# Four output banks from pair 2 on, and another order of the products behind the branch

**Trace summary.** How to read it: one execution, slowest core, us unless ns; L and a number is a source line. 1 busy time by engine, 2 the same in 40 slices (tenths; PEclk the granted TensorE clock), 3 DMA queues, 4 the chain that set the end, 5 groups by cost and what they waited for, 6 DMA issues and landing times.

```text
span 101.0 us, 2224 instructions
## 1 busy us (share of the span) xinstructions
PE 87.4 (87%) x850; PEld 40.8 (40%) x851; DVE 69.1 (68%) x221; ACT 32.2 (32%) x79; POOL 27.3 (27%) x56
## 2 busy tenths in 40 slices
PE   4998999999999999999998969999999669998000
PEld 1442244333233496776485215357533222343000
DVE  0085377969979969889999983788773528889300
ACT  5420000004154249900202986824504342220000
POOL 6666000005400002980000000792543172050000
PEclk9999999999999999999999999999999999999975
DMA  1599999999999700000000000403976457998970
GB/s 39 177 390 308 316 420 419 403 406 411 409 415 404 265 3 0 6 0 0 0 0 6 0 3 6 193 21 138 378 278 251 198 218 281 406 403 330 395 259 24
DMA packets 7674, 21.65 MB, mean 214 GB/s; under 512 B 907, under 2 KB 1611, under 8 KB 7627
## 3 DMA queue, kind: packets, MB, share of 16 engines
q1 hardware_dynamic: 7660, 21.47, 55.3%
HBM read 12.03 MB, written 9.44 MB: 213 GB/s over the span
## 4 chain that ended last, share of the span: by engine, by line
PE 61%; DVE 26%; issue 3%; ACT 1%; DVEq 1%; POOL 1%; POOLq 0%
PE ps L1260 15%; PE ps L1151 8%; PE ps L1081 7%; PE ps L1114 6%; PE ps L1239 5%; DVE x L956 5%; PE ps L638 3%; PE ps L594 3%; PE ps L1274 2%; PE ps L1223 2%; PE ps L1161 2%; PE ps L1170 2%; DVE uh L610 2%; DVE junk L602 2%; DVE mm L546 1%
## 5 line engine op out<-in xcount | busy, mean ns | idle before, releaser
L956 DVE TENSOR_TENSOR x<-ps,x 128x512 f32<-128x512 f32 x28 | 17.9, 685 | 9.1 <-PE ps L1260 9.0
L1260 PE MATMUL ps<-wst,uu 64*128 64x512 f32 x64 | 19.1, 634 | 0.9 <-DVE x L956 0.9
L1081 PE MATMUL ps<-x,pcs 128*64 128x512 f32 x64 | 16.8, 614 | 0.3 <-DVE ul L616 0.3
L354 POOL TENSOR_TENSOR sc<-sc,zb 128x256 f32<-128x256 f32 x8 | 5.6, 736 | 18.6 <-ACT sc L426 18.6
L1260 PEld LDWEIGHTS ps<-wst,uu 64*128 64x128 f32 x64 | 6.2, 185 | 8.2 <-issue 6.2
L441 ACT ACTIVATE wst<-ps 128x256 f32<-128x256 f32 x16 | 5.3, 382 | 8.1 <-PE ps L1239 8.1
L364 POOL TENSOR_TENSOR xc<-xc,tmpc 128x512 f32<-128x512 f32 x4 | 5.1, 1268 | 8.0 <-ACT tmpc L455 8.0
L638 PE MATMUL ps<-idle 128*128 128x512 bf16 x18 | 5.9, 466 | 1.5 <-POOL idle L287 1.4
L341 POOL TENSOR_TENSOR r<-mid,upm 128x512 f32<-128x512 f32 x2 | 2.5, 1268 | 15.8 <-DVE mid L845 13.4
L360 POOL TENSOR_TENSOR x<-x,tmp 128x512 f32<-128x512 f32 x4 | 5.1, 1272 | 6.0 <-ACT tmp L448 6.0
L397 ACT ACTIVATE zb<-mid 32x512 f32<-32x512 f32 x2 | 1.3, 628 | 17.1 <-DVE mid L845 17.1
(11 more groups left out here) (156 smaller groups left out, 145.2 us busy)
## 6 DMA issues: line engine op xcount, KB each, us to landing
x<-xb SPq DMA_DIRECT2D x16, 512.0 KB, 8.5
out<-x SPq DMA_DIRECT2D x15, 512.0 KB, 3.1
wq<-wd SPq DMA_DIRECT2D x4, 512.0 KB, 5.4
xc<-xb SPq DMA_DIRECT2D x4, 256.0 KB, 9.3
out<-xc SPq DMA_DIRECT2D x4, 256.0 KB, 3.1
out<-x SPq DMA_DIRECT2D x2, 256.0 KB, 4.3
wq<-wr SPq DMA_DIRECT2D x1, 264.0 KB
pcs<-pc SPq DMA_DIRECT2D x1, 96.0 KB, 1.9
```

What stands on the lines that cost most here:

```text
L354: last = nc.gpsimd.tensor_tensor(sc[:, qs, k, :], sc[:, qs, k, :], zb[:, qs, k, :], op)
L956: nc.vector.tensor_tensor(place, out_bank(j, c, r)[:, :].rearrange("p (h t) -> p h t", h=2), place, ALU.add).then_inc(o_dve, 1)
L1081: last = nc.tensor.matmul(y_bank(j)[h * D:(h + 1) * D, :], pcs[:, c, :], x[:, j, c, h, :], start=(c == 0), stop=(c == 1 and j not in Y_RES ...
L1260: nc.tensor.matmul(out_bank(j, c, r)[:, :], uu[rows, c * 128:(c + 1) * 128], wst[rows, j % 4, :, :].rearrange("p h t -> p (h t)"), start=T ...
```

**Starting point.**

| | us |
|---|---|
| three runs: median, lowest, highest | 102.33, 102.29, 103.84 |
| the profiled execution | 102.69 |
| its span | 101.0 |
| TensorE busy in the span | 87.4 (87%) |
| VectorE busy | 69.1 (68%) |
| ScalarE busy | 32.2 (32%) |
| GpSimd busy | 27.3 (27%) |
| adds into x on VectorE (L956), 28 of them | 17.9 |
| output matmuls (L1260), 64 records | 19.1 |

**Computes.**

```python
N, D = (288, 64)                       # x: (32, 256, 288) float32, cond: (32, 288)
U, _ = jnp.linalg.qr(P)                # (288, 64)
v = jax.nn.silu(cond) @ W.T + b        # one skew-symmetric 64x64 matrix for each of 32 batches
A = A.at[:, iu, ju].set(v).at[:, ju, iu].set(-v)
R = expm(A)
z = jnp.einsum('btn,nd->btd', x, U)
z_rot = jnp.einsum('btd,bde->bte', z, R)
x_rot = x + jnp.einsum('btd,nd->btn', z_rot - z, U)
```

**Modification.** The border between two banks and four moves from pair 4 to pair 2 (MIXED = 2), in the bank's choice, the counts and the waits; VectorE then adds all four halves of pairs 2 and 3, and ScalarE's copies and GpSimd's adds for them go. TensorE's list behind the branch is put in another order, and the lists of VectorE, ScalarE, GpSimd and the stores follow it. The low terms of group 2 move ahead of the branch on ScalarE, and the scaling of u moves behind the last copy of y.

```diff
+MIXED = 2
-            return 3 * j + max(0, j - HG // 2)
+            return 3 * j + max(0, j - MIXED)
-            return pe_[2 * c + r] if j >= HG // 2 else pe_[r]
+            return pe_[2 * c + r] if j >= MIXED else pe_[r]
...
# stores
-                if j in (3, 6):
-                    store_rest(j // 3 + 1)
+                if j in (0, 3, 6):
+                    store_rest((j + 3) // 3 if j else 0)
...
-                if j < 2:
-                    store_rest(j)
+                if j == 1:
+                    store_rest(1)
...
# GpSimd
             add_rest(1)
-            add_main(2)
             add_rest(2)
-            add_main(3)
             add_rest(3)
...
# ScalarE
             fourth(2)
+            low_terms(2)
             fourth(3)
-            turned()
+            turned_x()
             y_out(4)
...
             y_out(6)
+            turned_u()
             w_out(0)
+            cross_fourth()
             w_out(1)
-            cross_fourth()
-            low_terms(2)
             low_terms(3)
             rest_out(0)
             w_out(2)
             main_out(0)
-            w_out(3)
             double_cos(2)
             double_cos(3)
+            w_out(3)
             main_out(1)
             rest_out(1)
-            main_out(2)
...
# VectorE
+            outer(2)
+            outer(3)
             add(0, 0, 0)
             add(0, 0, 1)
-            outer(2)
-            outer(3)
-            add(0, 1, 0)
             series(2)
             series(3)
-            add(1, 0, 0)
-            add(1, 0, 1)
+            add(0, 1, 0)
             double_sin(2)
             double_sin(3)
             base(2)
             base(3)
-            add(1, 1, 0)
+            add(1, 0, 0)
+            add(1, 0, 1)
             last_double(2)
             last_double(3)
-            add(2, 0, 0)
+            add(1, 1, 0)
             later_f(2)
-            add(2, 0, 1)
             later_f(3)
...
-            for j in range(HG // 2, HG):
+            for j in range(MIXED, HG):
                 add(j, 0, 0)
                 add(j, 0, 1)
                 add(j, 1, 0)
...
# TensorE
                 w_product(0)
+                last_outer()
                 w_product(1)
                 pe.wait_ge(uu_sb, 1)
                 out_product(0, 0)
-                last_outer()
                 rest_product(0)
+                last_series()
                 w_product(2)
                 out_product(0, 1)
-                last_series()
+                double(2)
+                double(3)
                 out_product(1, 0)
                 w_product(3)
-                double(2)
-                double(3)
+                last_double(2)
+                last_double(3)
                 out_product(1, 1)
                 rest_product(1)
-                last_double(2)
-                last_double(3)
-                out_product(2, 0)
                 later_f(2)
                 later_f(3)
+                out_product(2, 0)
+                w_product(4)
                 out_product(2, 1)
-                w_product(4)
                 out_product(3, 0)
                 w_product(5)
+                out_product(3, 1)
                 rest_product(2)
-                out_product(3, 1)
+                w_product(6)
                 out_product(4, 0)
                 out_product(4, 1)
-                w_product(6)
+                w_product(7)
                 out_product(5, 0)
-                w_product(7)
                 out_product(5, 1)
                 rest_product(3)
```

More of the change, by code:

```diff
@@ L261, in _ @@
                 sp.dma_start(out_m[j, :, 0, :], x[:, j, 0, :, :].rearrange("p h t -> p (h t)")).then_inc(stored, 16)
-                if j in (3, 6):
-                    store_rest(j // 3 + 1)
+                if j in (0, 3, 6):
+                    store_rest((j + 3) // 3 if j else 0)
                 if j < HG - 1:
                     sp.wait_ge(o_dve, added_by(j + 1))
-                    if j < HG // 2:
+                    if j < MIXED:
                         sp.wait_ge(o_pool, j + 1)
@@ L466, in unturned, with turned_x, turned_u @@
                 nc.scalar.activation(uu[:, :], pe_[3][:, 0:N], ACT.Copy).then_inc(uu_raw, 1)
-            def turned():
+            def turned_x():
                 act.wait_ge(final, 3)
-                act.wait_ge(uu_raw, 1)
                 for h in range(2):
                     nc.scalar.activation(bdx[h * D:(h + 1) * D, :], x_t, ACT.Copy, scale=sg[0:D, 0:1]).then_inc(bd_act, 1)
+            def turned_u():
+                act.wait_ge(uu_raw, 1)
                 nc.scalar.activation(uu[:, :], uu[:, :], ACT.Copy, scale=sg[:, 0:1]).then_inc(uu_sb, 1)
@@ L531, in _ @@
             rest_out(2)
-            main_out(3)
             w_out(6)
@@ L1022, in _ @@
                 v.wait_ge(mid_sb[NPG - 1], 1)
+                v.wait_ge(low_sb[HPG], 1)
                 with v.If(redo):
@@ L1245, in out_product @@
                     pe.wait_ge(w_sb, j + 1)
-                half = HG // 2
-                if j == half and c == 1:
+                if j == MIXED and c == 1:
                     pe.wait_ge(f_dve, 2)
@@ L1250, in out_product @@
                     rows = slice(r * D, (r + 1) * D)
-                    if j < half and c == 1:
+                    if j < MIXED and c == 1:
                         pe.wait_ge(o_dve, added_by(j) + r + 1)
-                    elif j > half:
+                    elif j > MIXED:
                         pe.wait_ge(o_dve, added_by(j - 1) + 2 * c + r + 1)
```

**Forecast.** TensorE was taken to set the pace in the last third, the store queue close behind. From 102.3 us, 3.3 us of TensorE waits go and 0.6 us returns in the queue: 99.6 us, range 98.6 to 101.2.

**After the run.** The edit saved 2.5% of the run time.

| | before | after |
|---|---|---|
| median, us | 102.31 | 99.57 |
| lowest to highest, us | 101.73 to 103.84 | 99.52 to 99.77 |
| profiled execution, its span, us | 102.69, 101.0 | 99.61, 97.8 |

The ratio is 0.9754, with a 95% interval of 0.9711 to 0.9798: faster. A few executions ran over 1.5% above the fastest of the same kernel (103.84 us is one of before); all ratios leave them out and the medians do not, so the gain is 2.5 us by the ratio and 2.7 us by the medians.

A forecast was written before the change was run, and what follows sets the result against it.

The forecast's parts named there:

- four holes of 0.77, 0.78, 0.87 and 0.84 us: TensorE's waits at the second w product, a remainder product, pair 4 and pair 2's second output; all go, 3.3 us less.
- The two bank waits: TensorE waiting for VectorE at pair 4 (0.87 us) and in pair 2's second output (0.84 us); four banks remove both.
- the three terms there: Remainder product's wait for ScalarE's copy (0.78 us), pair 4's bank wait (0.87), pair 2's second output (0.84); all go.
- the outer product fills the 0.77 us in front of the second w product: TensorE waits there for ScalarE's copy of the first w; a 1 us outer product was to fill the hole.
- The 0.3 us by which the turned u was to delay the first copy of w: Scaling of u, now after y 6, delays the first w copy by about 0.3 us; the outer product covers it.
- w 6 and w 7 ahead of outputs give the copies time: Before a remainder product: copies get an output's time to finish, so TensorE's 0.78 us wait for ScalarE goes.
- that hole: TensorE's 0.78 us wait in front of a remainder product, counted in full among the 3.3 us saved before pair 6.
- the store queue takes back 0.3 to 0.6 us: At the last stores, DMA share already 1.02: outputs coming 3 us earlier queue, losing 0.3 to 0.6 us.
- VectorE's two more adds hide: Two extra adds, 0.68 us each, 1.4 us in all, hide where VectorE is busy only 1.84 of 4.00 us.
- The rival: VectorE's adds crowd the exponential's chain; each handoff opens some 0.7 us on TensorE, time 103 us; no separate chance given.

**Why the time came out as forecast, and which steps did not.**

The forecast was 99.6 us (98.6 to 101.2); the kernel takes 99.57 us. The size is right, the way to it only in part.

**Main cause.** Behind the exponential's last doubling, four output banks and the new order of the products work together: neither does it alone. The stretch on TensorE from the first w product to pair 6's first output takes 29.22 us in the kernel before, 27.84 with the new order and two banks, 29.10 with four banks in the old order, and 25.76 with both. The parts sum to 1.38 + 0.12 = 1.50 us and both give 3.46 us, so 1.96 us exist only together. In time, the new order with two banks took 102.84 us and four banks in the old order 102.50 us, neither faster than before (102.03 us beside them). With the lists up to the last doubling left as before, and only the banks and the order behind it changed, the stretch was 26.52 us, 2.70 of the 3.46 us, and the time 100.75 us (0.9851 of before, 0.9738 to 0.9964). The reason is in the banks' other user: in the old order the second output of pair 2 follows the later f products in the same banks, and with four banks alone it waited 1.17 us for VectorE to empty them. With the order alone, three outputs took 1.72, 1.53 and 1.54 us for 1.06 us of work each. The change puts later f ahead of both outputs of pair 2 and a w product between them, and then TensorE waits in front of none of them.

**Step: four holes of 0.77, 0.78, 0.87 and 0.84 us add up to 3.3 us.** The total came out (3.46 us), but not as a sum of independent terms. The two bank waits together (1.71 us) were worth 0.12 us with the old order and 2.08 us with the new one. They are one thing with the order. Nor did the parts come as forecast. Up to where the last doubling and the second remainder product are both done, TensorE gained 13.59 - 13.00 = 0.59 us, and not 0.77. Behind it the gain was 15.63 - 12.76 = 2.87 us, and the three terms there sum to 2.49. A part of the surplus is that outputs now follow each other directly: two of them in a row take 1.92 us in the chain, and two with another product between them 2 x 1.06 us. That the shortfall and the surplus offset each other is luck.

**Step: the outer product fills the 0.77 us in front of the second w product.** It does, but moved alone it gained nothing (stretch 29.32 us, 102.78 us): pair 0's second output then waited for adds that stood behind VectorE's outer step. In the whole change a gap of 0.45 us appears ahead of the series product, which waits for that outer step. The 0.3 us by which the turned u was to delay the first copy of w did not come: the copy starts 0.72 us after the first w product in both traces.

**Step: w 6 and w 7 ahead of outputs give the copies time, which removes the 0.78 us.** The wait did go, but by the rows those two moves are not what removes it. The remainder product waits for the copy of w 5, and in the kernel before neither w 6 nor w 7 nor the output behind them waits. What now stands between w 5 and the remainder is pair 3's second output, 1.06 us: so it is the remainder's own move that should count. No run moved it alone, and this is not shown; with the remainder, w 6 and w 7 put back together, the wait of 0.78 us was back.

**Step: that hole is worth its size in time.** This is not shown, and the times speak against it. In the same run TensorE took 1.21 us longer, but the kernel only 0.4 us (99.99 us), and the intervals overlap.

**Step: the store queue takes back 0.3 to 0.6 us.** The queue is there: with two late stores (1.05 MB) left out the changed kernel took 98.71 us, and the time from its last add to the end fell from 6.74 to 5.39 us. What the change lost to it newly can only be estimated. The last add ends 3.24 us earlier (3.46 us less on TensorE, 0.22 us later start), and the time fell by 2.5 us by the ratio and by 101.66 - 99.52 = 2.1 us between the lowest executions, which leaves 0.7 to 1.1 us. The kernel before had the same 6.70 us in its trace, but that was one of its longer executions (102.69 us); two traces with the old tail, or with banks alone, had 5.83 and 6.03 us, and by those the loss is 0.7 to 0.9 us. So the term was probably too small.

**Step: VectorE's two more adds hide.** Nearly: 30 adds instead of 28, VectorE's busy time 69.1 to 70.6 us, and the last seven adds begin 3.24 us earlier. But between 76 and 80 us VectorE is now busy for 3.77 us, where the forecast had counted on 1.84 of 4.00, and from 80.83 us it adds for 5.00 us without a break. Pair 5's outputs take 2.24 us there instead of 1.92, and their weight loads wait 0.3 us for VectorE's adds: there VectorE now holds TensorE. The rival, a hole of 0.7 us at each of the four handoffs of the exponential's chain, did not come: the series product has its 0.45 us, and doubling, last doubling and later f follow their neighbours without an idle entry on TensorE.

**Not forecast: the start is 0.22 us later.** Group 2's low terms now come earlier, so GpSimd's two additions for them run from 54.49 to 55.90 us, and VectorE's combining step, which starts at 55.33 us, falls into them. The longest of the eight instructions of that kind on VectorE, before and after:

```profile
L692 DVE SCALAR_TENSOR_TENSOR r<-zz,zb x8: 403/418/426, 37.5 to 58.3; 128x256 f32<-128x256 f32 x8
```

```profile
L692 DVE SCALAR_TENSOR_TENSOR r<-zz,zb x8: 401/418/853, 37.6 to 58.5; 128x256 f32<-128x256 f32 x8
```

(minimum, median, maximum in ns). One took 853 ns instead of 418. VectorE's test results, which TensorE waits for ahead of the branch, then come 0.21 us later (the last is started at 58.10 instead of 57.89 us). The four traces with early low terms have a maximum of 853 or 859 ns, and w 0 starts 1.53 to 1.55 us after the start of the last y product; the four with late ones have at most 426 ns and 1.32 or 1.33 us. The Trainium skill, "SBUF — State Buffer", section "Who interferes with whom", says that a VectorE instruction with two SBUF inputs contends with a GpSimd instruction that reads SBUF, over a shared port pair that is an exclusive lock. This instruction has two SBUF inputs (zz and zb), GpSimd's additions read sc and zb, and the trace agrees: 853 ns against 418 ns. That the early low terms are what delays the start rests on this pattern of eight traces; no kernel changed them alone.

**What to carry to other kernels.**

When a buffer is doubled, look at who else used the new half and where in each engine's list it is given back: here four banks gained nothing while their other user stood between pair 2's outputs. Gaps in a trace may not be summed as if they were independent; fill one and read where the next handoff stands, and compare the time between two fixed instructions, since a wait can turn into busy time: an idle entry of 0.87 us went and TensorE gained 0.35. And a gap on the pacing engine near the end of a kernel may be worth less than its length when the stores behind it already fill the DMA engines: 1.21 us on TensorE was 0.4 us of time here, from four executions of each kernel with intervals that overlap.

**What the hardware showed that was not expected.**

- VectorE comes late out of the branch. Its middle step ends at 60.52 us and its sequencer reaches the first wait behind the branch only at 61.89 us, though the product waited for had ended at 60.86 us. In the chain of the kernel after:

```profile
60.52 1.38 issue
61.89 0.02 DVEq L930
```

  All five traces in which VectorE's outer step is the first thing behind the branch have 1.30 to 1.53 us of idle time there. In the kernel before this hid behind the wait for the first output (62.29 us).
- The same instructions ahead of the branch start up to 1.1 us apart between traces. In one a matmul starts at 54.27 instead of 53.29 us, with a wait of 0.71 us for a load of weights far in front of it. Differences of this size in a single span are not the change's.
